# A state-space scan in which GpSimd makes one of four products with B, and copies, norm and next-group work stand elsewhere

## The diff under test

On odd states VectorE makes only the first half's product with B. ScalarE copies B to SBUF (`b_sb`), and GpSimd makes the second half's product from it; VectorE makes both products of the next even state before it scans that half. On ScalarE the exponential of the next state stands ahead of the copy of C. The skip term act * D is now two TensorE products with a diagonal matrix (`skip`, made once) at states 5 and 7, and the gate is one operation for each half. The split of B and C into bf16 parts is made by ScalarE's copies and VectorE's subtractions; the deltas of the next group stand ahead of the last scan. The output product stands at states 0 and 1, the norm's mean, centring, variance and root at states 3 to 7, and the second half of the next delta product at 8 and 9, behind the root.

```diff
@@ -342,7 +346,22 @@
         block = ctx.enter_context(nc.Block())
-        OUT_AT, D_AT, Z_AT, BC_AT, NORM_AT = 2, 5, 9, 13, 14
+        ADD_AT, CENTRE_AT = 3, 5
+        OUTPUT = {0: 0, 1: 1}
+        DELTA = {2: (0, 0), 4: (0, 1), 8: (1, 0), 9: (1, 1)}
+        MEAN_AT, VAR_AT = 3, 6
+        SKIP = {5: 0, 7: 1}
+        BC = {10: 0, 11: 1}
+        Z_ABS, Z_POS, Z_EXP, Z_LOG = range(4)
+        PIECES = {5: ((Z_ABS, 0),), 9: ((Z_POS, 0), (Z_EXP, 0)), 11: ((Z_LOG, 0), (Z_ABS, 1)), 13: ((Z_POS, 1), (Z_EXP, 1))}
+        SQUARE_AT, ROOT_AT = 5, 7
+        PAIR = 2 * MT - 1
+        PRODUCTS = D_STATE // 2 * PAIR
+        def products(n):
+            return n // 2 * PAIR + (PAIR if n % 2 else MT)
...
@@ -487,6 +506,12 @@
             def scan_group(g):
                 for n in range(D_STATE):
+                    if n % 2:
+                        k = n * MT + MT - 1
+                        item(pool, b_kept, g * (D_STATE // 2) + n // 2)
+                        item(pool, dx_done, g * MT + (MT - 1))
+                        item(pool, scan_done, g * (D_STATE * MT) + (k - NH_BUF)) if k >= NH_BUF else None
+                        nc.gpsimd.tensor_tensor(dbx[k % NH_BUF], dx[MT - 1], b_sb, ALU.mult).then_inc(dbx_pool[0], 1)
...
+            def split(g):
+                item(act_e, bc_done, g)
+                A(bc_parts, bank[6][:], ACT.Copy).then_inc(bc_step[0], 1)
+                item(act_e, bc_step, g * 4 + 1)
+                A(bc_parts[0:64], r1[0:64], ACT.Copy).then_inc(bc_step[0], 1)
+                item(act_e, bc_step, g * 4 + 3)
+                A(bc_parts[0:32], r2[0:32], ACT.Copy).then_inc(bc_split[0], 1)
...
@@ -608,31 +641,56 @@
                 A(prstd, prstd, ACT.Exp, scale=-0.5).then_inc(p_rstd[0], 1)
             def scan_group(g, first, last):
-                for k in range(D_STATE * MT):
-                    n, m = divmod(k, MT)
-                    b = k % NDA
-                    if 0 <= k - Z_AT * MT < 4 * MT and not last:
-                        prepare(g + 1, k - Z_AT * MT)
-                    if k < MT:
+                def decay(n, m):
+                    k = n * MT + m
+                    if n == 0:
                         item(act_e, delta_done, g * MT + m)
-                    act_e.wait_ge(scan_done[0], g * (D_STATE * MT) + (k + 1 if k >= NDA else NDA))
+                    act_e.wait_ge(scan_done[0], g * (D_STATE * MT) + (k + 1))
                     d3 = delta[m].rearrange("p (s t) -> p s t", t=SEQ)
-                    a3 = dA[b].rearrange("p (s t) -> p s t", t=SEQ)
+                    a3 = dA[k % NDA].rearrange("p (s t) -> p s t", t=SEQ)
                     A(a3[:, :, 1:], d3[:, :, 1:], ACT.Exp, scale=a_neg[:, m, n:n + 1]).then_inc(dA_done[0], 1)
-                    if m == 0:
-                        item(act_e, c_ready, g * D_STATE + n)
-                        slot(act_e, hc0_done, g * D_STATE + n)
-                        slot(act_e, hc1_done, g * D_STATE + n)
-                        A(c_sb[n % 2], bank[1][:], ACT.Copy).then_inc(c_kept[0], 1)
-                    if k == NORM_AT * MT + MT - 1 and not first:
-                        square_of(g + -1)
-                if not first:
-                    root_of(g + -1)
+                def keep_b(n):
+                    item(act_e, dbx_done, g * PRODUCTS + (products(n) - 1))
+                    slot(act_e, dbx_pool, g * (D_STATE // 2) + n // 2)
+                    A(b_sb, bank[0][:], ACT.Copy).then_inc(b_kept[0], 1)
+                def keep_c(n):
+                    item(act_e, c_ready, g * D_STATE + n)
+                    slot(act_e, hc0_done, g * D_STATE + n)
+                    slot(act_e, hc1_done, g * D_STATE + n)
+                    A(c_sb[n % 2], bank[1][:], ACT.Copy).then_inc(c_kept[0], 1)
+                decay(0, 0)
+                decay(0, 1)
+                keep_c(0)
+                decay(1, 0)
+                for n in range(1, D_STATE, 2):
+                    decay(n, 1)
+                    keep_b(n)
+                    keep_c(n)
+                    if n + 1 < D_STATE:
+                        decay(n + 1, 0)
+                        if not last:
+                            for piece, m in PIECES.get(n, ()):
+                                prepare(g + 1, piece, m)
+                        if n == SQUARE_AT and not first:
+                            square_of(g + -1)
+                        if n == ROOT_AT and not first:
+                            root_of(g + -1)
+                        decay(n + 1, 1)
+                        keep_c(n + 1)
+                        decay(n + 2, 0)
+                if not last:
+                    prepare(g + 1, Z_LOG, 1)
+                    split(g + 1)
...
+                V.tensor_scalar(skip[m], ident[:], mpar[:, m, D_SK:D_SK + 1], None, ALU.mult).then_inc(skip_made[0], 1)
...
@@ -824,28 +885,23 @@
             steps = D_STATE * MT
-            def inputs(g):
-                cols = ds(g * GROUP, GROUP)
-                item(dve, bc_done, g)
-                V.tensor_copy(bc_parts, bank[6][:]).then_inc(bc_step[0], 1)
+            def deltas(g):
                 for m in range(MT):
                     item(dve, z_log, g * MT + m)
                     item(dve, z_pos, g * MT + m)
                     V.tensor_tensor(delta[m], zpos[m], zlog[m], ALU.add).then_inc(delta_done[0], 1)
+            def inputs(g):
+                cols = ds(g * GROUP, GROUP)
                 item(dve, bc_step, g * 4)
                 V.tensor_tensor(r1, bank[6][:], bc_parts, ALU.subtract).then_inc(bc_step[0], 1)
-                item(dve, delta_done, g * MT)
-                V.tensor_tensor(dx[0], delta[0], act[0][:, cols], ALU.mult).then_inc(dx_done[0], 1)
-                item(dve, bc_step, g * 4 + 1)
-                V.tensor_copy(bc_parts[32:64], r1[32:64])
-                V.tensor_copy(bc_parts[64:P], r1[64:P]).then_inc(bc_step[0], 1)
+                for m in range(MT):
+                    item(dve, delta_done, g * MT + m)
+                    V.tensor_tensor(dx[m], delta[m], act[m][:, cols], ALU.mult).then_inc(dx_done[0], 1)
                 item(dve, bc_step, g * 4 + 2)
-                V.tensor_tensor(r2[64:96], r1[64:96], bc_parts[64:96], ALU.subtract).then_inc(bc_step[0], 1)
-                item(dve, bc_step, g * 4 + 3)
-                V.tensor_copy(bc_parts[64:96], r2[64:96]).then_inc(bc_split[0], 1)
-                item(dve, delta_done, g * MT + 1)
-                V.tensor_tensor(dx[1], delta[1], act[1][:, cols], ALU.mult).then_inc(dx_done[0], 1)
+                V.tensor_tensor(r2[0:32], r1[0:32], bc_parts[0:32], ALU.subtract).then_inc(bc_step[0], 1)
             def gate(g):
@@ -853,11 +909,7 @@
                 slot(dve, mo_done, g)
                 for m in range(MT):
                     item(dve, y_step, g * steps + (steps - MT + m))
-                    V.scalar_tensor_tensor(out=gated[m], in0=act[m][:, cols], scalar=mpar[:, m, D_SK:D_SK + 1], in1=bank[4 + m][:],
-                                           op0=ALU.mult, op1=ALU.add).then_inc(y_skip[0], 1)
-                for m in range(MT):
-                    item(dve, y_skip, g * MT + m)
-                    V.tensor_tensor(gated[m], gated[m], sgate[m][:, cols], ALU.mult).then_inc(g_done[0], 1)
+                    V.tensor_tensor(gated[m], bank[4 + m][:], sgate[m][:, cols], ALU.mult).then_inc(g_done[0], 1)
             def add_output(g):
                 cols = ds(g * GROUP, GROUP)
@@ -865,6 +917,26 @@
                 V.scalar_tensor_tensor(out=x1T[:, cols], in0=bank[7][:], scalar=mpar[:, 0, B_OUT:B_OUT + 1], in1=x1T[:, cols],
                                        op0=ALU.add, op1=ALU.add).then_inc(mo_used[0], 1)
+            def products_of(g, n, halves):
+                item(dve, b_ready, g * D_STATE + n)
+                for m in halves:
+                    k = n * MT + m
+                    if n == 0:
+                        item(dve, dx_done, g * MT + m)
+                    if k >= NH_BUF:
+                        item(dve, scan_done, g * steps + (k - NH_BUF))
+                    V.tensor_tensor(dbx[k % NH_BUF], dx[m], bank[0][:], ALU.mult).then_inc(dbx_done[0], 1)
+            def scan_of(g, n, m):
+                k = n * MT + m
+                item(dve, dA_done, g * steps + k)
+                if n % 2 and m:
+                    item(dve, dbx_pool, g * (D_STATE // 2) + n // 2)
+                else:
+                    item(dve, dbx_done, g * PRODUCTS + (products(n) - (MT - m if n % 2 == 0 else 1)))
+                slot(dve, (hc0_done, hc1_done)[m], g * D_STATE + n)
+                V.tensor_tensor_scan(hst[k % NHC], dA[k % NDA], dbx[k % NH_BUF], 0.0, ALU.mult, ALU.add).then_inc(scan_done[0], 1)
...
@@ -877,33 +949,36 @@
             def scan_group(g, first, last):
                 for n in range(D_STATE):
-                    if n == OUT_AT + 3 and not first:
+                    if n == ADD_AT and not first:
                         add_output(g + -1)
```

(115 more changed lines are left out.)

## The computation

```python
x = x + mamba(layernorm(x))            # 16 sequences x 256 tokens x 128
x = x + attention_layers(layernorm(x)) # 6 layers

# mamba: D_INNER 256, D_STATE 16
act   = silu(causal_conv(x @ W_in + b_in) + conv_b)
delta = softplus(act @ W_delta + b_delta)
B, C  = act @ W_B, act @ W_C
h_t   = exp(delta_t * A) * h_(t-1) + (delta_t * act_t) * B_t     # per state n
y_t   = sum over n of h_t * C_t + act_t * D_skip
out   = (y * silu(x @ W_gate + b_gate)) @ W_out + b_out
```

## Where the time went without the edit

| what | before |
|---|---|
| time, median of 3 runs | 3771.71 us (3763.31 to 3772.99) |
| profiled execution, its own time | 3762.99 us |
| its span | 3761.2 us |
| VectorE (DVE) busy, span | 3144.7 us, 84% |
| VectorE busy from 200 to 560 us | 342.82 of 360 us |
| TensorE (PE) busy, span | 3503.5 us, 93% |
| ScalarE (ACT) busy, span | 2644.4 us, 70% |
| GpSimd (POOL) busy, span | 2424.0 us, 64% |
| mean granted TensorE clock, span | 0.982 |

### Its profile

How to read it: one execution, slowest core, us unless ns; L and a number is a source line. 1 busy time by engine, 2 the same in 40 slices (tenths; PEclk the granted TensorE clock), 3 DMA queues, 4 the chain that set the end, 5 groups by cost and what they waited for, 6 DMA issues and landing times.

```text
span 3761.2 us, 148676 instructions
## 1 busy us (share of the span) xinstructions
PE 3503.5 (93%) x61280; PEld 2220.5 (59%) x61280; DVE 3144.7 (84%) x4377; ACT 2644.4 (70%) x4969; POOL 2424.0 (64%) x2197
## 2 busy tenths in 40 slices
PE   6676776899999999999999999999999999999998
PEld 2222222566666666666666666666666666666665
DVE  6999998888888878888888888888888788888884
ACT  5554554677777777777777777777777777777775
POOL 0554554876766667766667676666666676667672
PEclk9899899999999999999999999999999999999999
DMA  3000000111111110111111111111111111111111
GB/s 79 1 0 0 0 0 0 32 32 32 32 43 43 38 33 29 34 46 38 38 33 32 43 43 35 31 32 32 49 38 37 30 31 43 43 38 32 32 32 39
DMA packets 64427, 120.20 MB, mean 32 GB/s; under 512 B 18196, under 2 KB 35986, under 8 KB 63634
## 3 DMA queue, kind: packets, MB, share of 16 engines
q1 hardware_dynamic: 63762, 110.70, 10.1%
HBM read 20.50 MB, written 2.10 MB: 6 GB/s over the span
## 4 chain that ended last, share of the span: by engine, by line
PE 79%; DVE 2%; issue 2%; ACT 1%; POOL 0%; POOLq 0%; DVEq 0%; ACTq 0%
PE qk L1186 17%; PE trb L1045 10%; PE ob L1247 10%; PE vob L1192 9%; PE vob L1255 8%; PE sc L1274 7%; PE sc L1223 6%; PE ob L1045 4%; PE sc L1281 3%; PE sc L1217 2%; PE vob L1297 1%; PE vob L1309 1%; DVE ssq L933 0%; DVE arena L927 0%; DVE arena L928 0%
## 5 line engine op out<-in xcount | busy, mean ns | idle before, releaser
L519 POOL TENSOR_TENSOR arena<-arena,rnorm 128x512 f32<-128x512 f32 x768 | 787.0, 1046 | 898.3 <-ACT rnorm L653 897.7
L512 POOL TENSOR_TENSOR arena<-arena 128x512 f32<-128x512 f32 x768 | 963.6, 1276 | 21.5 <-DVE arena L928 21.5
L1186 PE MATMUL qk<-wqkv,xs 128*128 128x512 f32 x1536 | 731.5, 599 | 17.9 <-issue 11.0
L660 ACT ACTIVATE arena<-trb 128x512 f32<-128x512 f32 x768 | 462.6, 602 | 405.5 <-PE trb L1045 405.4
L927 DVE TENSOR_TENSOR arena<-qk,tab_q 128x512 f32<-128x512 f32 x384 | 263.5, 686 | 413.1 <-ACT arena L646 405.6
L495 POOL TENSOR_TENSOR arena<-arena 128x512 f32<-128x512 f32 x256 | 300.3, 1182 | 339.8 <-DVE arena L897 329.1
L1045 PE MATMUL trb<-ident,arena 128*128 128x128 f32 x3076 | 484.1, 280 | 10.1 <-ACT arena L660 7.7
L1186 PEld LDWEIGHTS qk<-wqkv,xs 128*128 128x128 f32 x1536 | 292.8, 191 | 310.1 <-issue 292.4
L933 DVE TENSOR_REDUCE ssq<-arena 128x16 f32<-128x1024 f32 x384 | 463.9, 1208 | 0.0
L646 ACT ACTIVATE arena<-qk 128x512 f32<-128x512 f32 x768 | 426.4, 587 | 41.9 <-PE qk L1186 31.0
L1045 PEld LDWEIGHTS trb<-ident,arena 128*128 128x128 f32 x3076 | 347.8, 141 | 141.5 <-issue 95.8
(11 more groups left out here) (155 smaller groups left out, 5848.1 us busy)
## 6 DMA issues: line engine op xcount, KB each, us to landing
arena<-arena SPq DMA_DIRECT2D x192, 384.0 KB, 3.2
arena<-arena SPq DMA_DIRECT2D x192, 64.0 KB, 3.0
wqkv<-in_L_ffn_Wqkv SPq DMA_DIRECT2D x18, 512.0 KB, 3.8
wo<-in_L_ffn_Wo SPq DMA_DIRECT2D x6, 512.0 KB, 5.6
arena<-in_L_attn_x SPq DMA_DIRECT2D x8, 256.0 KB, 4.7
out<-arena SPq DMA_DIRECT2D x8, 256.0 KB, 2.2
w<-in_L_ffn_W SPq DMA_DIRECT2D x6, 341.0 KB, 3.2
arena<-in_sel SPq DMA_DIRECT2D x1, 1024.0 KB, 4.9
```

The source lines that it names most:

```text
L512: nc.gpsimd.tensor_tensor(ts[c * 2 + j][:, heads], tu[:, 0, heads], tu[:, 1, heads], ALU.add).then_inc(summed[0], 1)
L519: nc.gpsimd.tensor_tensor(part, part, rnorm[j][:, 8 * h:8 * h + 8].unsqueeze(2).to_broadcast([P, 8, HEAD]), ALU.mult) \
L660: A((qT, kT)[j][u][:, 4 * h:4 * h + 4, at_col:at_col + P], TRB.rearrange("p (a t) -> p a t", a=4), ACT.Copy) \
L1186: MM(QK[:, 512 * h:512 * h + 512], lhsT=xs[u][:, c * P:(c + 1) * P], rhs=wqkv[:, col:col + 512], start=True, stop=True) \
```

## Forecast, written ahead of the run

The prediction took VectorE to set the time in the eight scan groups: 3.5 + 3.5 + 1.9 + 0.5 = 9.4 us a group, about 70 over eight, less some 12, giving 3714 us, range 3692 to 3742.

## On the chip

Run time went down by 1.6%.

The changed kernel took 3709.3 us, the median of four runs (3706.84 to 3710.26), where the kernel before took 3769.47 (3763.31 to 3772.99) beside it: a ratio of 0.9841 with a 95% interval of 0.9824 to 0.9858, faster by 60.2 us. The profiled execution took 3706.84 us, 56.15 less than that of before.

What follows compares the result with a forecast made beforehand.

Steps and rivals of the forecast that it cites:

- The product moved to GpSimd: Scan groups' states: eight of 32 products leave VectorE; two states take 6.4 us instead of 6.84, saving 3.5 us a group.
- The turn: Change to the next group: casts and two skip operations go, one scan moves behind the deltas; 3.5 us less a group.
- The mean's wait: Norm in the scan groups: the mean, made two states earlier than its use, removes 1.9 us of waiting a group.
- Exponentials ahead of the copy of C: ScalarE's order in the scan groups: takes perhaps 0.5 us a group of the later waits for exponentials.
- The 12 us taken off: Deduction from about 70 us over eight groups: some 12 for GpSimd nearly full and TensorE's lower clock after a turn.
- The way to slower: GpSimd's operations take 1.6 us beside VectorE's; its five set 8 us for two states, about 3800 us; slower 0.04.
- the first term: The forecast's saving from moving eight of 32 products a group from VectorE to GpSimd: 3.5 us a group.

## Afterwards

### Why the time came out where it was predicted, though the sum was made up wrongly

The forecast was 3714 us, range 3692 to 3742, faster with a chance of 0.91; the kernel took 3709.3. The end is right, in part by luck. The forecast took 9.4 us a group off, less 12 us in all for a nearly full GpSimd and TensorE's lower clock; the trace shows 7.83 a group. By the trace the product's steady part is worth 3.1 a group instead of 3.5, the turn 1.5 instead of 3.5, the waits for exponentials 1.35 instead of 0.5, and the 12 us, taken off for another reason, covered what was missing.

The cause of the measured outcome is for the most part the rearranged schedule around the scans, and only for a small part GpSimd's product. With that product put back on VectorE and all else left changed, the kernel took 3715.7 us: 6.4 of the 60.2 us belong to the product and 53.8 to the rest (in the traces, up to the start of the attention layers, 11.2 of 56.0 belong to it). VectorE, which sets the pace, needs 7.83 us less a group (69.06 to 61.23), and still 6.04 less with no product on GpSimd. These 6.04 are the work of the turn moved to ScalarE and TensorE (the casts, other subtractions, skip, gate and scaling went from 6.36 to 3.00 us), the wait for the norm's mean (1.88) and the waits for exponentials (1.35), less 0.60 of new waits and small changes. The largest single part of them is VectorE's work where one group of 512 tokens gives way to the next (the turn), 3.36: with its casts and the skip back on VectorE, and the rest changed, the kernel took 3740.0 us, 30.7 more.

- **The product moved to GpSimd, put at 3.5 us a group.** This term was mis-sized: 1.79 a group in the trace and 6.4 us in all. Its steady part was nearly right: two states take 6.45 us (6.4 forecast, 6.84 before), which makes 3.1 a group, and products with B cost VectorE 3.60 less a group. What was missed is what GpSimd's extra work does to VectorE's operations with two inputs in SBUF. The two deltas at the turn took 3.17 us while GpSimd ran two operations, and 1.63 with the product back on VectorE. The terms were added as if independent.
- **The turn, put at 3.5 us less.** In the changed kernel VectorE's operations of the turn give only 1.5 (from 9.42 to 7.89); without the product on GpSimd they give 3.1. The removed casts and skip operations, 3.24 in the kernel before, did go. What the forecast left out is that operations which stay would take longer: the two deltas took 3.17 instead of 1.74, and the two products dx 1.74 instead of 1.32.
- **The mean's wait, put at 1.9.** Right, 1.88 to nothing. What lay behind was larger than the term: with centring one state after the residual instead of two, the kernel took 3739.0 us, 29.7 more. VectorE then waited 3.10 us a group, the granted clock of TensorE fell from 0.91 to 0.86 between 170 and 530 us, and the waits for B's spread grew from 0.51 to 1.73 a group.
- **Exponentials ahead of the copy of C, put at 0.5.** Too low: waits of 1.35 us a group went, and 0.51 for B's spread came. With the copy of C first again and nothing else undone the kernel took 25.3 us more; with the copy of C first and all products on VectorE, 10.9 more than with all products there (5.8 of them in the scan part). The order matters more once the copy of B hangs behind the exponential, as VectorE then waits for the spread, 0.70 us in a pair of states where the changed kernel waits for nothing.
- **The 12 us taken off** for a nearly full GpSimd and for TensorE's lower clock made up for a cost that lay elsewhere, and that is the luck in the result. GpSimd was busy for 280.66 of 360 us and did not set the pace in the steady states, though its product arrived only 0.04 us before the scan that needs it. The turn's deltas took the reserve: 1.43 us more a group than before, 10 us over seven turns.
- **The way to slower**, operations of GpSimd at 1.6 us each beside VectorE's, did not come in the states, where VectorE's products read B from PSUM: GpSimd's took 1.09 to 1.29 us each there, as in the kernel before (1.09 to 1.28). It did come at the turn, where GpSimd's operation took 1.55 us.

The kernel before already showed in small what the first term left out. Timeline of its turn, an operation of GpSimd and VectorE's first delta:

```profile
367.39 1.10 POOL L495 TENSOR_TENSOR arena<-arena 128x512 f32<-128x512 f32 x1 [0.76 <-DVE arena L897]
...
367.81 1.22 DVE L835 TENSOR_TENSOR arena<-arena 128x512 f32<-128x512 f32 x1
```

The second delta, with GpSimd idle, took 0.68 us.

The effects of the single undoings, 30.7, 29.7, 25.3 and 6.4 us, add up to 92 us, more than the 60.2 gained. They are not shares: a pause put into the schedule is followed by others (with the early centring by 1.22 us more a group of waiting for B's spread), and the run with the early centring has a longer wait (3.10 us) than the kernel before had (1.88). How much of the 53.8 us each part of the schedule would bring on the kernel before is open: no such run was made.

### What to carry to other kernels

When work moves from VectorE to GpSimd, look at every VectorE operation with two SBUF inputs that stands beside GpSimd's new work, and price it by a row in which GpSimd is busy; the saved instructions are the gross gain only. Look, too, at how long the untouched part of the program took: here it differed by up to 7.4 us between profiles, as much as the product's whole effect. Where one engine sets the pace, undo each part of a combined change alone before crediting the part with the name: here 54 of 60 us (45 of 56 in the scan part of the traces) came from short operations and waits at the turn, the mean and one order on ScalarE. A wait in the middle of the steady loop costs more than its length when TensorE's clock falls behind it, as with the early centring (3.10 us of waiting, 4.82 lost a group); waits of 0.70 us, spread over the states, did not make it fall. One state more between producer and reader was worth 29.7 us.

### What the runs showed of the hardware

In the scan groups VectorE and GpSimd hindered one another each time that a VectorE operation with both inputs in SBUF met an operation of GpSimd, in one direction or the other. A 128x512 f32 addition on VectorE took 0.68 us alone, 1.22 beside one operation of GpSimd, and 1.75 and 1.57 in a row beside two. GpSimd's product went from 1.09 to 1.28 us to 3.86 beside four such operations in a row; VectorE's four then took 0.67 us each, as alone. The trace shows no idle time for it, only longer instructions. VectorE's products with B in PSUM kept their 0.59 to 0.60 us in a row beside a busy GpSimd. The Trainium skill, "SBUF — State Buffer", section "SBUF: two separate sides", says that the port pair which VectorE and GpSimd share is "an exclusive lock", held for the whole instruction, also for VectorE operations with two SBUF inputs against a GpSimd operation that reads SBUF. The traces agree: two deltas and two GpSimd operations between 337.42 and 340.67 us take turns (VectorE's two take 3.24 us, 1.28 alone), and the 3.86 us operation ended 0.96 us after the last of the four.

A lone product followed by the scan that reads it took 0.70 us from start to start, in 309.89 to 310.59 us of the changed kernel, against 0.59 to 0.60 for products in a row: 0.11 us more where the next operation reads the result. That this reading is the reason is argued from these two cases and was not tested alone. Over eight lone products a group it is 0.9 us of the 4.7 that eight fewer products should save.

TensorE's clock fell to its lower level at each turn, behind pauses of TensorE. With the casts and the skip back on VectorE, TensorE paused for 1.61 and 1.73 us between 286 and 291 us, and the granted clock is 0.50 from 290.1 to 307.0 us and 1.00 before and behind that, the levels of 1.2 and 2.4 GHz. A pause of 4.00 us fell into that stretch:

```profile
298.73 0.61 PE L1200 MATMUL qk<-arena 128*128 128x512 bf16 x1 [4.00 <-DVE arena L930]
...
302.59 3.62 PE L1219 MATMUL sc<-arena,ident 128*128 128x512 f32 x4
...
307.61 0.38 PE L1200 MATMUL qk<-arena 128*128 128x512 bf16 x1
```

At the lower level a spread of B took 0.61 us and four passes of additions 3.62; behind it they took 0.38 and 1.88. In the changed kernel, whose longest pause at a turn is 1.72 us, the lower level lasted for about 10 us (granted clock 0.50 from 345 to 355 us) instead of 17.
